# A graph layer over eight batches on one core: filler matmuls in TensorE's early waits, another order of the u and g halves, two W products one row block later

### Which function is being tuned?

```python
def layer(H, W, A):                      # B, N, F = 8, 2048, 128
    HW = einsum('bnf,fo->bno', H, W)
    A_norm = relu((A + A.T) * 0.5)
    D = sum(A_norm, axis=1)
    D_safe = where(D > 0, D, 1.0)
    d_inv_sqrt = where(D > 0, D_safe ** (-0.5), 0.0)
    DAD = d_inv_sqrt[:, None] * A_norm * d_inv_sqrt[None, :]
    L_norm = eye(N) - DAD
    return relu(einsum('nm,bmo->bno', L_norm, HW))

h = maximum(layernorm(x), 0.0)
out = x + layer(h, W, adj)
```

### What was edited?

Three things. (1) PE_ORDER: two W steps in shells 0 and 1 grow from 12 to 20 and from 20 to 32 matmuls, and four new V steps with 25 matmuls in all are put ahead of T2.0, C1, T3.0 and M2.0. A V step first waits for the tp bank of the next use, and then writes its fillers there. The other steps keep their order. (2) In the batches that prepare a next batch, ACT does both g_hi calls after strip j = 2's u_hi rather than one ahead of relu_out and u_hi of j = 2 and one ahead of those of j = 3, and DVE does strip j = 2's u_lo ahead of the first g_lo rather than behind it. (3) During batch 1's first strip the W products of batch 0's last two strips come at row blocks 10 and 14, before at 9 and 13. In the later batches the W product in the first strip comes at row block 8, before at 10.

```diff
         PE_ORDER = (
-            "W40 T0.0 T0.1 W12 T0.2 T0.3 T0.4 W20 T1.0 W6 T1.1 W6 P0.0 T1.2 P0.1 T1.3 P0.2 C0 M0.0 M0.1 "
-            "T2.0 M1.0 T2.1 P0.3 T2.2 T2.3 C1 M1.1 T3.0 M2.0 T3.1 P1.0 P1.1 T3.2 T3.3 P1.2 C2 P1.3 M2.1 "
...
+            "W40 T0.0 T0.1 W20 T0.2 T0.3 T0.4 W32 T1.0 W6 T1.1 W6 P0.0 T1.2 P0.1 T1.3 P0.2 C0 M0.0 M0.1 "
+            "V8 T2.0 M1.0 T2.1 P0.3 T2.2 T2.3 V8 C1 M1.1 V7 T3.0 V2 M2.0 T3.1 P1.0 P1.1 T3.2 T3.3 P1.2 "
...
@@ vector: batch(b, par, b_index)
                 normalize(b + 1, 0, 1 - par)
                 normalize(b + 1, 1, 1 - par)
+                u_lo(c + 2, 2)
                 g_lo(b + 1, 0, 1 - par)
-                u_lo(c + 2, 2)
                 g_lo(b + 1, 1, 1 - par)
                 u_lo(c + 3, 3)
@@ scalar: batch(b, par, ln, last)
                 for j in range(NCH - 1 if last else NCH):
-                    if ln and j >= NCH - 2:
-                        g_hi(b + 1, j - (NCH - 2), 1 - par)
                     c = NCH * b + j
-
                     relu_out(c - 1, (j - 1) % NCH, 2 * b + (j - 1) // 2)
                     u_hi(c, j)
+                    if ln and j == NCH - 2:
+                        g_hi(b + 1, 0, 1 - par)
+                        g_hi(b + 1, 1, 1 - par)
@@ tensor
-            def keep_warm(n):
+            def keep_warm(o, n):
                 for _ in range(n):
-                    nc.tensor.matmul(acc[:, 0, 0:P], ident16[:, :], ident16[:, :], start=True, stop=True)
+                    nc.tensor.matmul(o, ident16[:, :], ident16[:, :], start=True, stop=True)
...
-            for kind, k, *i in steps:
+            for n, (kind, k, *i) in enumerate(steps):
...
                 elif kind == "W":
-                    keep_warm(k)
+                    keep_warm(acc[:, 0, 0:P], k)
+                elif kind == "V":
+                    use = next(u for u in steps[n:] if u[0] in "TCM")
+                    bank_free(pe, *use)
+                    keep_warm(tp[:, bank_of(*use), 0:P], k)
...
-            TAIL = (3, 6, 9, 13)
+            TAIL = (3, 6, 10, 14)
...
-                        if m == (HALF + 2 if j == 0 else HALF) and not (j == 0 and first):
+                        if m == HALF and not (j == 0 and first):
                             times_w(c - 1, (j - 1) % NCH)
```

### What did one profiled run look like?

How to read it: one execution, slowest core, us unless ns; L and a number is a source line. 1 busy time by engine, 2 the same in 40 slices (tenths; PEclk the granted TensorE clock), 3 DMA queues, 4 the chain that set the end, 5 groups by cost and what they waited for, 6 DMA issues and landing times.

```text
span 405.1 us, 6921 instructions
## 1 busy us (share of the span) xinstructions
PE 393.9 (97%) x2556; PEld 209.7 (52%) x2556; DVE 165.6 (41%) x569; ACT 135.6 (33%) x328; POOL 109.6 (27%) x122
## 2 busy tenths in 40 slices
PE   6789999999999999999999999999999999999996
PEld 6666676545444444444444444444444444444455
DVE  2989998732058004620165004800364005700002
ACT  1897898587104120311104110401113110411021
POOL 1022255536034110451045102431045104401111
PEclk9989999999999999999999999999999999999999
DMA  8999999901500140012201040014001130010001
GB/s 247 338 338 343 333 261 227 159 3 53 157 0 26 53 129 2 26 54 73 58 8 44 26 129 0 26 52 128 2 26 53 31 99 2 30 50 26 28 26 53
DMA packets 66937, 37.64 MB, mean 93 GB/s; under 512 B 16480, under 2 KB 65120, under 8 KB 66912
## 3 DMA queue, kind: packets, MB, share of 16 engines
q1 hardware_dynamic: 66912, 37.30, 34.0%
HBM read 25.23 MB, written 8.39 MB: 83 GB/s over the span
## 4 chain that ended last, share of the span: by engine, by line
PE 68%; DVE 17%; POOL 5%; ACT 4%; issue 3%; DMA 1%; SPq 0%; POOLq 0%; DVEq 0%; ACTq 0%
PE acc L1319 18%; PE acc L1321 18%; PE acc L1320 18%; DVE stage L929 7%; DVE stats L917 5%; POOL rstd L542 4%; PE tp L1289 3%; PE acc L1431 3%; PE tp L1302 2%; DVE mv L922 2%; PE tp L1326 2%; DMA x<-in_x_dram 1%; ACT stage L1091 1%; PE tp L1327 1%; PE tp L1328 1%
## 5 line engine op out<-in xcount | busy, mean ns | idle before, releaser
L1319 PE MATMUL acc<-mat,g 128*128 128x512 f16 x496 | 188.5, 380 | 0.2 <-DVE g L672 0.2
L1320 PE MATMUL acc<-mat,g 128*128 128x512 f16 x496 | 188.5, 380 | 0.0
L1321 PE MATMUL acc<-mat,g 128*128 128x512 f16 x496 | 188.4, 380 | 0.0
L715 DVE SCALAR_TENSOR_TENSOR stage<-stage,acc 128x512 f16<-128x512 f16 x31 | 21.2, 685 | 181.7 <-ACT stage L1091 181.5
L1321 PEld LDWEIGHTS acc<-mat,g 128*128 128x128 f16 x496 | 48.6, 98 | 58.8 <-issue 0.6
L1319 PEld LDWEIGHTS acc<-mat,g 128*128 128x128 f16 x496 | 48.6, 98 | 52.1 <-issue 0.7
L1320 PEld LDWEIGHTS acc<-mat,g 128*128 128x128 f16 x496 | 48.6, 98 | 51.4 <-issue 0.3
L1224 ACT ACTIVATE stage<-tp,y_out 128x128 f32<-128x128 f32 x124 | 35.4, 369 | 96.3 <-PE tp L1328 93.7
L1091 ACT ACTIVATE stage<-acc 128x512 f16<-128x512 f32 x31 | 18.6, 600 | 71.7 <-PE acc L1321 71.7
L1242 ACT ACTIVATE g<-stage 128x1024 f16<-128x1024 f32 x12 | 12.8, 1068 | 71.8 <-DVE stage L929 71.8
L534 POOL TENSOR_TENSOR stage<-stage 128x512 f32<-128x512 f32 x15 | 21.9, 1457 | 55.3 <-ACT stage L1224 55.3
(11 more groups left out here) (82 smaller groups left out, 357.3 us busy)
## 6 DMA issues: line engine op xcount, KB each, us to landing
out_dram<-stage SPq DMA_DIRECT2D x31, 256.0 KB, 2.3
stage<-in_x_dram SPq DMA_DIRECT2D x8, 512.0 KB, 5.1
mat<-in_adj_dram SPq DMA_DIRECT2D x13, 256.0 KB, 7.6
x<-in_x_dram SPq DMA_DIRECT2D x6, 512.0 KB, 4.8
mat<-in_adj_dram SPq DMA_DIRECT2D x11, 192.0 KB, 7.1
stage<-in_adj_dram SPq DMA_DIRECT2D x3, 512.0 KB, 5.9
stage<-in_adj_dram SPq DMA_DIRECT2D x1, 960.0 KB, 7.1
stage<-in_adj_dram SPq DMA_DIRECT2D x1, 896.0 KB, 9.1
```

The lines of the kernel that those rows point to most:

```text
L715: nc.vector.scalar_tensor_tensor(out=u16[:, j % 2, 1], in0=u16[:, j % 2, 0], scalar=U_DOWN, in1=acc[:, j, :], op0=ALU.mult, op1=ALU.subtra ...
L1319: nc.tensor.matmul(acc[:, j, :], g[:, par, m, 0, :], blocks(m, a, b, 0), start=(m == 0), stop=False)
L1320: nc.tensor.matmul(acc[:, j, :], g[:, par, m, 1, :], blocks(m, a, b, 0), start=False, stop=False)
L1321: return nc.tensor.matmul(acc[:, j, :], g[:, par, m, 2, :], blocks(m, a, b, 1), start=False, stop=(m == NB - 1))
```

### How long did it take before?

| | before |
|---|---|
| median of 3 runs (lowest to highest) | 405.45 us (405.09 to 405.96) |
| the profiled execution's own time | 407.06 us |
| its span in the trace | 405.1 us |
| PE busy | 393.9 us, 97% of the span |
| DVE / ACT / POOL busy | 165.6 / 135.6 / 109.6 us |
| the three product matmuls (L1319, L1320, L1321) | x496 each, 380 ns each |
| PE's clock in 40 slices of the span, in tenths of full | 9, 9, 8, then 9 in every slice (9 is 90% or more) |

### What did the forecast say?

PE, busy 97% of the span, was taken to bound the kernel. Gains of 2.2 + 0.4 + 0.8 = 3.4 us took 405.45 to 402.1 us, with 400.6 to 404.3 us eight times in ten.

### What happened to the run time?

Change in run time: -0.74%.

| | before | after |
|---|---|---|
| median (lowest to highest), 4 runs each | 405.51 us (405.09 to 405.96) | 403.22 us (402.78 to 403.37) |
| ratio after / before | | 0.9926, 95% interval 0.9899 to 0.9953 |
| the profiled execution's own time | 407.06 us | 403.37 us |
| its span, PE busy | 405.1, 393.9 us | 401.5, 394.0 us |

The kernel is 2.3 us faster by the medians. The two traces differ by more, 3.6 us, because the traced execution of before was a long one; the runs further down show what it had. PE's listed busy time is the same because two things offset each other: the changed kernel issues 45 more matmuls (2601 against 2556), all fillers, and the traced execution of before had a stretch at a low clock, which lengthens what is listed as busy (in experiments 2 to 4, with 2556 matmuls and no such stretch, PE was busy 391.6 to 391.8 us).

What follows compares the result with a forecast made beforehand.

Steps and rivals of the forecast that it cites:

- PE bounds the kernel: Whole kernel: PE is busy 97% of the span, so only its waits and its slow clock can be won back.
- The u and g halves: Strip j = 2 of six batches: with u_lo first, PE's wait of 0.36 us each goes, 2.2 us in all.
- u_lo is late also because its hi half stands behind a g_hi on ACT: Strip j = 2: with u_lo first and its hi half not behind a g_hi, u_lo ends near 171.4 us.
- The delayed g halves hold up nobody: Batches preparing a next one: the g halves now done later are needed only a strip later; no time lost.
- The W product one row block later: Batch 1's first strip: a row block later, PE's one wait for relu_out goes, worth about 0.4 us.
- The V fillers: PE's existing gaps: 25 V matmuls fit there and buy no work by themselves, but may keep the clock up.
- The clock, 0.8 us on average: 26 to 30 us: 1.7 us at stake, 60% that the clock stays up, part lost to new waits; 0.8 us counted.

Runs made afterwards that it cites:

- experiments 2 to 4: Against the kernel before (405.93 us): everything but the new filler list, 403.11 us; only the u_lo swap on DVE, 403.68 us; only ACT's new order, 406.01 us.

### Why was the prediction right, and where one term was not?

**The main cause** of the measured 2.3 us is one line moved on DVE. In six batches PE waited for u_lo of strip j = 2, the lo half that its W products read, because DVE did a g_lo of 1.21 us ahead of it. With that swap alone the kernel took 403.68 us where the kernel before took 405.93, 2.25 us less, and the list of what PE waits for has no u_lo in it any more, outside the last strip. The move of a W product by one row block adds about 0.4 us. Together that is 2.6 to 2.7 us, more than the 2.3 us of the first comparison, and what the later ones gave: 2.8 us with everything but the fillers (403.11 against 405.93), 2.7 us with the changed kernel once more (403.08 against 405.81).

- *PE bounds the kernel, so only waits and a slow clock can be won.* Right for the waits: PE's listed busy time stayed at 394 us (393.9 before), and after the change PE waits for nothing between 60 and 390 us of the trace. Of the slow clock the median had nothing to give, as said below.
- *The u and g halves, 2.2 us.* Right in mechanism and size. What carried it was reading the loss from starts: the profile lists 0.20 us of idle time for each wait, but 0.36 us passes beyond the usual step of 0.22 us. Six times 0.20 would have given 1.2 us; the swap alone gave 2.25.
- *u_lo is late also because its hi half stands behind a g_hi on ACT.* The earlier hi half was not needed. The new ACT order alone gave 406.01 us against 405.93, nothing, since DVE came to u_lo no earlier. With the DVE swap alone the hi half was as late as before and u_lo still made it, by 0.15 us. The ACT edit widens that margin to 0.8 us (u_lo ends at 169.51 us, PE takes it at 170.34), and gives no time.
- *The delayed g halves hold up nobody.* Right: no wait for them appears.
- *The W product one row block later, 0.4 us, for the one wait for relu_out.* Right, though this edit was never run by itself: the wait is gone, it was there with the DVE swap alone and with the ACT order alone, and between the kernel with the DVE swap alone and the one with every edit but the fillers the traces differ by 0.4 us from first to last W product. The medians differ by 0.57 us, which is within their intervals.
- *The V fillers (matmuls whose output nobody reads) cost nothing where they fill gaps that PE has anyway.* Right: in the three traces with them the first W product starts at 87.6, 87.6 and 87.9 us, and in three without them whose clock stayed up at 87.6, 87.7 and 88.1.
- *The clock, 0.8 us on average.* **This is the step that failed.** With the new fillers alone the kernel took 406.01 us against 405.93: nothing. The prediction took the fall of the clock between 26 and 30 us, seen in one trace, for a property of the kernel. It is one of some of its executions: 27 of 36 executions of the kernel before kept a clock of 0.999 or 1.0 and took 405.3 to 406.1 us, and 9 had one of 0.995 or 0.996 and took 406.8 to 407.8. The traced execution took 407.06 us where the median was 405.45, and that difference, shown beside its span from the start, was the sign. The size of a fall was well judged, 1.7 us at stake against 1.6 us between the means of the nine and the 27, and it did not end in new waits. But a term priced from that trace is relative to 407 us, and the sum was taken from the median, which held no such fall. Without the 0.8 us the prediction would have been 402.9 us, and 403.2 was measured.

The fillers are not idle, though. In 19 executions with the new list the clock fell in none, in 59 without it in 12, and with 32 of the old fillers taken out it was low in all 8, with 407.38 us for the median. The old fillers are thus shown to hold the clock up; that the new ones do more is likely, and not shown. A fall costs about 1.6 us and came in a quarter of the executions of the kernel before, so by estimate the new list is worth up to 0.4 us in the mean, and nothing in the median. The means with the new fillers alone and of the kernel before beside it are 405.94 and 406.26 us.

The Trainium skill, "TensorE: Matmul & The Clock Gate", section "What's actually happening", says that the slower clock is the default and that the engine's recent activity releases it, and that the number of slow matmuls at a kernel's start varies from one run of the same kernel to the next. The runs agree with the first: with 32 fillers less the clock was low in 8 of 8 executions. What varies here is a later stretch, from 26 us in the trace: the same kernel with the same work was granted 0.995 or 0.996 in 9 of 36 executions and at least 0.999 in the rest.

### What carries over to other kernels?

Read a wait of a pipelined engine from start to start, against the usual step: here 0.36 us where the idle column said 0.20, and multiplied by six that was the difference between 1.2 and 2.2 us. When an operand is late, look at what stands ahead of its last producer in that engine's own order before moving anything upstream. And before a slow stretch in one trace is priced, compare the traced execution's own time with the median of the runs: if it is longer by about what the stretch would cost, the median does not have it.

### What did the runs show of the hardware?

Taking 32 filler matmuls out of waits for transfers cost 1.6 us in the median (407.38 against 405.81 us), and in the traced execution the clock was at half from about 10 to 16 us and again from about 27 to 30. A granted clock of 0.987 over its span of 405.6 us is 5.3 us of full clock missing, much more than was lost. In the first stretch PE waited for a transfer anyway, and the transpose behind it started at 13.37 us, with the fillers and a full clock at 13.32; only what followed came late, the first product matmul at 16.39 us rather than 15.36. No long pause stands ahead of the fall in the kernel before: between 20 and 26 us PE's longest listed idle time was 0.55 us. Between 24 and 26 us PE was busy 1.56 of 2 us in an execution whose clock then fell, and 1.22 of 2 us in one whose clock stayed full; what decides between them for one and the same program, these traces don't show.
